# Expert layer of a two-layer block on one core: routing work three tiles ahead, and part of it moved from VectorE to GpSimd

## The chip, the cores and the metric

The kernel runs on one core of a Trainium2 chip. The metric is device time of one execution in microseconds (us). The five engines of the core (TensorE, VectorE, ScalarE, GpSimd, SyncE) each work through an own list of instructions in order and wait for each other by semaphores. In profiles they are PE (PEld is its weight load), DVE, ACT, POOL and SP.

## The reference

The input is 8192 tokens of 256 values. A gated linear-attention layer comes first; it is not touched here. Then a product-key expert layer: each token has 8 heads, each head picks 8 of 4096 experts.

```python
q = batch_norm(layernorm(x) @ w_q).reshape(b, n, 2, H, KD)           # H = 8 heads, two halves
sim = einsum('pbnhd,hkpd->pbnhk', q, keys)                           # 64 keys in each half
sx, ix = top_k(sim[0], 8);  sy, iy = top_k(sim[1], 8)
all_scores  = sx[..., :, None] + sy[..., None, :]                    # 64 candidate pairs
all_indices = ix[..., :, None] * 64 + iy[..., None, :]
scores, pk = top_k(all_scores, 8)
indices = take_along_axis(all_indices, pk)                           # 8 experts a head
h = gelu(einsum('bnd,bnhkd->bnhk', x, down_embed[indices]))
out = einsum('bnhk,bnhkd->bnd', softmax(scores) * h, up_embed[indices])
```

## The kernel before

Three stages follow each other: attention (to about 1390 us of the profile), folding of weights (to about 1420 us), and `experts` (the rest, some 2340 us), which is the one that changes.

**What `experts` does.** Nothing is gathered. The 8192 tokens are 64 tiles (m) of 128 tokens. For each tile, all 4096 experts are computed densely by matmul (`hidden`, then gelu on ScalarE into `stage`, called `gh`), and multiplied by a dense matrix of routing weights, which TensorE builds from one-hot factors (`weights`, into `ps_a`). The product (`gate` on VectorE, L1644) goes back into `gh`. It is split into a 16-bit high part (`high` on ScalarE, L1432) and the rest (`low` on GpSimd, L1381), and `combine` on TensorE multiplies both with the up table into `ps_o`. `finish` (VectorE, L1651) scales, adds the residual and hands the tile to a store.

**Routing of a tile.** `sims` (TensorE) makes the scores `ps_s`. On VectorE: `largest` (16 MAX8, L1557), `sums` (candidate sums, L61 to L65), `indices` (16 FIND_INDEX8, L1568), `best` (L1574, L1576), `places` (L1580), `marks` (the one-hot `oh` of the chosen places, L1586), `normal` (softmax denominators, L1592, L1594), `experts_of` (the reduction to expert numbers, L1599) and `routed` (L1604 to L1613: the rows `rt` of high and low expert digit and weight in two parts). GpSimd does `decode` (the code of each candidate, L1364 to L1366 and L61 to L65) and `lookup` (`oh` times code into `ohc`, L1374). ScalarE takes the exponential (`softmax_exp`, L1403), pads `rt` (`pad`), TensorE turns it (`turn`), and ScalarE spreads it into `rtt` (`turned`, L1417). From `rtt` VectorE makes one-hot pieces for each quarter c of the tile: `high_hot` (`uh`, L1631) and `low_hot` (`vl`, L1634, L1636, L1637), which feed `weights`.

**Order.** It is written out by hand: on each engine a function `period(m, ...)`, run once for each tile, has eight steps j (0 to 7), and the places of the calls in it fix what runs beside what. The period of tile m on VectorE has gate(0) to gate(7) with the one-hot pieces of tile m (and at the end the first ones of m + 1), and between them the routing of tile m + 2. TensorE does, in step j, weights(m, j), hidden(m + 1, j) and combine(m - 1, j), and in steps 5 to 7 the sims of tile m + 3. Two tiles are routed ahead of the loop. weights(m, 2c) waits for low_hot(m, c); gate(j) waits for weights(j); combine(m, 0) waits for all eight low parts of tile m. On GpSimd a low part waits for its high part alone, and so runs at whatever VectorE does then:

```python
            def period(m, it, i, first, left):
                for j in range(AG):
                    low(m, i, j)
                    if left > 2 and j == 3:
                        decode(m + 2)
                    if left > 2 and j == 5:
                        lookup(m + 2)
```

SyncE loads a tile's inputs and stores a finished tile in each period.

Of the kernel before, what the change touches and what calls it, by code (L numbers as in the profile page):

```python
# [1208 lines left out]
def experts(nc, x1_dram, x2t_dram, out, stage, res):  # L1209
# [10 lines left out]
    with ExitStack() as ctx:  # L1220
# [31 lines left out]
        eq = sb("eq", [P, FH * TOPK])  # L1252
# [24 lines left out]
        s_oh = sem("e_oh")  # L1277
        s_ohc = sem("e_ohc")
        s_ec = sem("e_ec")
        s_rt = sem("e_rt")  # L1280
        s_rtp = sem("e_rtp")
        s_tr = sem("e_tr")
        s_rtt = sem("e_rtt")
        s_oc = sem("e_oc")
# [15 lines left out]
        def later(it, i, k):  # L1300

            return it + (i + k) // 2, (i + k) % 2

# [15 lines left out]
        def _(sp):  # L1319
# [25 lines left out]
            def period(m, it, i, first, left):  # L1345
                if left > 2:
                    load_xt(m + 2, i)
                if left > 4:
                    load_xs(m + 4, i)
                load_x1(m, i)  # L1350
                if not first:
                    store(m - 1, 1 - i)

            passes(sp, period)
            store(SUBTILES - 1, 1)
# [3 lines left out]
        def _(pool):  # L1359
            def decode(m):  # L1360
# [7 lines left out]
                pairs(nc.gpsimd, code, ix[:], iy[:])  # L1368
                pool.drain()

            def lookup(m):
                pool.wait_ge(s_oh, m + 1)
                reach(pool, s_ec, m)
                nc.gpsimd.tensor_tensor(ohc[:], oh[:], code[:].rearrange("p h (o c) -> p h o c", o=1).broadcast_to(  # L1374
                    [P, FH, TOPK, CAND]), ALU.mult).then_inc(s_ohc, 1)
# [9 lines left out]
            for m in range(2):  # L1385
                decode(m)
                lookup(m)
# [12 lines left out]
        def _(act):  # L1400
# [39 lines left out]
            turned(0, 1)  # L1440

            def period(m, it, i, first, left):
                for j in range(AG):
# [3 lines left out]
                    if left > 1:  # L1447
                        if j == 0:
                            pad(m + 1)
# [3 lines left out]
                    if left > 2 and j == 4:  # L1453
                        softmax_exp(m + 2)
# [4 lines left out]
        def _(pe):  # L1459
# [72 lines left out]
            sims(2, 1, 0, 0, SIM_STEPS)  # L1532

            def period(m, it, i, first, left):
                for j in range(AG):
# [7 lines left out]
                    if not first:  # L1543
                        combine(m - 1, 1 - i, j)

            passes(pe, period)
            for j in range(AG):
                combine(SUBTILES - 1, 1, j)

        @block.vector  # L1550
        def _(dve):
# [11 lines left out]
            def indices(m, lo, hi):  # L1563
                if lo == 0:
                    reach(dve, s_ohc, m)
# [16 lines left out]
            def marks(m):  # L1582
                dve.drain()
                nc.vector.tensor_copy(posh[:], pos[:])
                dve.drain()
                nc.vector.tensor_tensor(oh[:], inner(posh[:], CAND),  # L1586
# [8 lines left out]

            def experts_of(m):

                dve.wait_ge(s_ohc, m + 1)
                nc.vector.tensor_reduce(ecode[:].rearrange("p (h k) -> p h k", k=TOPK), ohc[:], AX.X, ALU.add).then_inc(s_ec, 1)  # L1599

            def routed(m):
                dve.drain()  # L1602
                reach(dve, s_rtp, m)
                nc.vector.scalar_tensor_tensor(pf[:], ex[:], PSCALE, inner(rs[:], TOPK), ALU.mult, ALU.mult)  # L1604
                nc.vector.scalar_tensor_tensor(rt[:, 2].rearrange("p (h k) -> p h k", k=TOPK), ex[:], PSCALE,
                                               inner(rs[:], TOPK), ALU.mult, ALU.mult)
                dve.drain()
                nc.vector.tensor_scalar(eq[:], ecode[:], 1.0 / ELO, -(ELO - 1) / (2.0 * ELO), ALU.mult, ALU.add)  # L1608
                nc.vector.tensor_tensor(rt[:, 3], pf[:].rearrange("p h k -> p (h k)"), rt[:, 2], ALU.subtract)
                dve.drain()  # L1610
                nc.vector.tensor_scalar(rt[:, 0], eq[:], ROUNDER, -ROUNDER, ALU.add, ALU.add)
                dve.drain()
                nc.vector.scalar_tensor_tensor(rt[:, 1], rt[:, 0], -float(ELO), ecode[:], ALU.mult, ALU.add).then_inc(s_rt, 1)  # L1613
# [14 lines left out]
            def high_hot(m, c):  # L1628
                dve.wait_ge(s_rtt, NQ * m + c + 1)
                reach(dve, s_a, (m - 1) * AG + 2 * c + 2)  # L1630
                nc.vector.tensor_tensor(split(uh[c][:]), whole(iota), along(c, 0, EHI), ALU.is_equal)  # L1631
# [21 lines left out]
            for m in range(2):  # L1653
# [5 lines left out]
                places(m)  # L1659
                marks(m)  # L1660
                normal(m)
                experts_of(m)
                routed(m)
# [4 lines left out]
            def period(m, it, i, first, left):  # L1668
                gate(m, i, 0)
                if left > 2:  # L1670
                    largest(m + 2)
                low_hot(m, 1)
                gate(m, i, 1)
                if left > 2:
                    sums(m + 2)
                    indices(m + 2, 0, 8)
                high_hot(m, 2)
                gate(m, i, 2)
                if left > 2:
                    indices(m + 2, 8, QG)  # L1680
                low_hot(m, 2)
                gate(m, i, 3)
                if left > 2:
                    best(m + 2)
                    places(m + 2)
                high_hot(m, 3)
                gate(m, i, 4)
                low_hot(m, 3)
                if left > 2:
                    marks(m + 2)  # L1690
                gate(m, i, 5)
                if left > 2:
# [100 lines left out]
```

## Time and profile before

| | |
|---|---|
| time, median of 3 runs | 3766.24 us (3763.55 to 3766.70) |
| the profiled execution | 3764.52 us |
| its span, first to last instruction | 3762.7 us |
| DVE busy | 3470.7 us (92%) |
| PE busy | 3084.1 us (82%) |
| POOL busy | 1982.3 us (53%) |
| ACT busy | 1525.1 us (41%) |

The span holds everything that the engines do; 1.8 us of the execution's time lie outside it. Busy shares are means over three stages. Two instructions of an engine overlap a little at their ends in the records (fill and drain), so the distance from start to start is what an instruction costs in a row of them, some 0.07 us less than its duration on VectorE. L numbers are lines of the kernel before.

### The profile page before, as it was taken

Reading aid. Unit: us, or ns where it says so; the run is one execution under the profiler, and the core shown is the slowest. Engines: PE = TensorE matmul, PEld = TensorE weight load, DVE = VectorE, ACT = ScalarE, POOL = GpSimd, SP = SyncE. Lnnn points to the kernel's source line nnn. Section 1 sums busy time; section 2 is a strip of 40 time slices with the busy share of each in tenths; the row PEclk is TensorE's granted clock in tenths of the full one; section 3 lists DMA queues with packets and bytes.
Section 4 is the critical chain, followed back from the end, with each engine's and each line's share of the span. In section 5 each row is a group of like instructions: output and inputs, shape, how many; then the busy total and the mean of one; then the engine's idle time right before and its main releaser. Section 6 shows DMA issues by size and latency. Waiting matters only on the chain.

```text
span 3762.7 us, 86735 instructions
## 1 busy us (share of the span) xinstructions
PE 3084.1 (82%) x31299; PEld 2227.0 (59%) x31299; DVE 3470.7 (92%) x9165; ACT 1525.1 (41%) x2231; POOL 1982.3 (53%) x1776
## 2 busy tenths in 40 slices
PE   5888888887888576888888888888888888888888
PEld 2333333343333264777777777777777777777777
DVE  5999999999999658999999999999999999999997
ACT  3333333332323133444444444444444444444444
POOL 4666666666666203545555455554555545545454
PEclk9899989999999768999999999999999999999999
DMA  3111111111110210000000000000000000000000
GB/s 102 28 48 31 31 44 42 36 31 43 41 34 26 58 45 18 13 17 17 11 17 11 17 17 11 17 11 17 17 11 17 11 17 17 11 17 11 17 15 10
DMA packets 87814, 94.29 MB, mean 25 GB/s; under 512 B 13376, under 2 KB 80864, under 8 KB 87104
## 3 DMA queue, kind: packets, MB, share of 16 engines
q1 hardware_dynamic: 87744, 93.39, 8.2%
q8 instruction: 40, 0.66, 0.1%
q14 instruction: 30, 0.25, 0.0%
HBM read 55.60 MB, written 25.17 MB: 21 GB/s over the span
## 4 chain that ended last, share of the span: by engine, by line
DVE 40%; DVEq 10%; issue 7%; PE 5%; POOL 0%; ACT 0%; DMA 0%; POOLq 0%
DVE stage L1644 7%; DVE vl L1636 6%; DVE i L1568 5%; DVE vl L1634 5%; DVE uh L1631 4%; DVE s L1557 3%; DVEq L1635 3%; DVEq L1602 2%; DVE vl L1637 2%; DVEq L1560 2%; DVE eq L1608 2%; DVEq L1575 1%; DVE pos L1580 1%; DVE ecode L1599 1%; DVE top L1574 1%
## 5 line engine op out<-in xcount | busy, mean ns | idle before, releaser
L1381 POOL TENSOR_TENSOR gp<-stage,gp 128x512 f16<-128x512 f32 x512 | 739.0, 1443 | 1092.9 <-ACT gp L1432 1080.2
L337 POOL TENSOR_TENSOR prod<-state,q_s 128x512 f32<-128x512 f32 x512 | 660.3, 1291 | 445.7 <-DVE state L632 442.7
L1432 ACT ACTIVATE gp<-stage 128x512 f16<-128x512 f32 x512 | 322.2, 629 | 1216.8 <-DVE stage L1644 1216.8
L1496 PE MATMUL ps_h<-ext,down_t 128*128 128x128 f16 x4096 | 768.3, 228 | 1.5 <-issue 1.5
L1497 PE MATMUL ps_h<-ext,down_t 128*128 128x128 f16 x4096 | 769.2, 228 | 0.0
L1495 PE MATMUL ps_h<-ext,down_t 128*128 128x128 f16 x4096 | 766.8, 228 | 0.7 <-ACT stage L1423 0.6
L632 DVE TENSOR_TENSOR_SCAN state<-fb,carry,kv 128x512 f32<-128x512 f32 x512 | 650.7, 1274 | 19.6 <-POOL prod L337 19.6
L1521 PE MATMUL ps_o<-up_s,gp 128*128 128x256 f16 x2048 | 575.5, 281 | 98.3 <-POOL gp L1381 98.1
L796 PE MATMUL o_ps<-prod,red 128*128 128x512 f32 x1024 | 571.0, 641 | 98.8 <-DVE og L569 96.7
L1522 PE MATMUL ps_o<-up_s,gp 128*128 128x256 f16 x2048 | 572.6, 280 | 0.0
L1523 PE MATMUL ps_o<-up_s,gp 128*128 128x256 f16 x2048 | 570.5, 279 | 0.0
L1511 PE MATMUL ps_a<-vl,uh 128*128 128x64 f16 x8192 | 332.5, 195 | 265.5 <-DVE vl L1637 265.4
L1511 PEld LDWEIGHTS ps_a<-vl,uh 128*128 128x128 f16 x8192 | 303.4, 99 | 318.3 <-DVE vl L1637 175.0
L1495 PEld LDWEIGHTS ps_h<-ext,down_t 128*128 128x128 f16 x4096 | 420.1, 103 | 22.9 <-ACT stage L1423 1.3
L1496 PEld LDWEIGHTS ps_h<-ext,down_t 128*128 128x128 f16 x4096 | 420.6, 103 | 21.6
L1497 PEld LDWEIGHTS ps_h<-ext,down_t 128*128 128x128 f16 x4096 | 421.5, 103 | 1.6 <-issue 1.6
L622 DVE TENSOR_TENSOR kv<-vb,k_s 128x512 f32<-128x512 f32 x512 | 350.5, 687 | 70.7 <-PE vb L788 47.0
L1644 DVE SCALAR_TENSOR_TENSOR stage<-ps_a,scl,stage 128x512 f32<-128x512 f32 x512 | 380.8, 744 | 2.4 <-PE ps_a L1511 2.3
L1423 ACT ACTIVATE stage<-ps_h,scl 128x512 f32<-128x512 f32 x512 | 347.1, 678 | 12.8 <-PE ps_h L1497 12.1
L1636 DVE TENSOR_TENSOR vl<-vl,rtt 128x1024 f16<-128x1024 f16 x256 | 321.0, 1254 | 21.7 <-issue 2.7
L1631 DVE TENSOR_TENSOR uh<-iota,rtt 128x2048 f16<-128x2048 f16 x256 | 311.0, 1215 | 0.0
L796 PEld LDWEIGHTS o_ps<-prod,red 128*128 128x128 f32 x1024 | 207.6, 207 | 174.5 <-DVE og L569 66.9
(221 smaller groups left out, 5452.5 us busy)
## 6 DMA issues: line engine op xcount, KB each, us to landing
v_s<-v_p SPq DMA_DIRECT2D x192, 64.0 KB, 2.0
x_in<-in_L_attn_x SPq DMA_DIRECT2D x16, 512.0 KB, 3.9
x_res<-in_L_attn_x SPq DMA_DIRECT2D x16, 512.0 KB, 3.9
x2t_dram<-x2t SPq DMA_DIRECT2D x16, 512.0 KB, 3.0
x_dram<-x SPq DMA_DIRECT2D x16, 512.0 KB, 4.0
exs<-x2t_dram SPq DMA_DIRECT2D x64, 128.0 KB, 2.1
ext<-x2t_dram SPq DMA_DIRECT2D x64, 128.0 KB, 2.0
ex<-x_dram SPq DMA_DIRECT2D x64, 128.0 KB, 2.1
```

The source lines that it names most:

```text
L337: nc.gpsimd.tensor_tensor(prod[:, u % NPROD, :], state[:, u % NS, :], q_s[b][:, u // D, :], ALU.mult).then_inc(s_prod, 1)
L632: nc.vector.tensor_tensor_scan(state[:, u % NS, :], fb[:], kv[:, u % 2, :], carry[b][:, u:u + 1], ALU.mult, ALU.add).then_inc(s_scan, 1)
L796: nc.tensor.matmul(o_ps[:], red[:, u % D, :], prod[:, u % NPROD, :], start=u % D == 0, stop=u % D == D - 1).then_inc(s_red, 1)
L1381: nc.gpsimd.tensor_tensor(gp[i][:, 1, :, ts], gh[i][:, j], gp[i][:, 0, :, ts], ALU.subtract).then_inc(s_gl, 1)
L1495: nc.tensor.matmul(out_k, down_t[:, 0, c, l, :], xt[i][:, 0, c, :], start=c == 0, stop=False)
L1496: nc.tensor.matmul(out_k, down_t[:, 0, c, l, :], xt[i][:, 1, c, :], start=False, stop=False)
L1497: last = nc.tensor.matmul(out_k, down_t[:, 1, c, l, :], xt[i][:, 0, c, :], start=False, stop=c == EG - 1)
L1511: last = nc.tensor.matmul(to, uh[c][:, p, :], vl[c][:, part, p, :].rearrange("p (b l) -> p b l", l=ELO), start=part == 0, stop=part == 1)
L1521: nc.tensor.matmul(ps_o[:, 0:E], gp[i][:, 0, l, :], up_s[:, 0, l, :], start=l == 0, stop=False)
L1522: nc.tensor.matmul(ps_o[:, 0:E], gp[i][:, 0, l, :], up_s[:, 1, l, :], start=False, stop=False)
L1523: last = nc.tensor.matmul(ps_o[:, 0:E], gp[i][:, 1, l, :], up_s[:, 0, l, :], start=False, stop=l == ELO - 1)
L1644: nc.vector.scalar_tensor_tensor(gh[i][:, j], ps_a[j % 2][:].rearrange("p b n l -> p l (b n)"), scl[:, 8:9], gh[i][:, j], ALU.mult, ALU.mu ...
```

## The change

1. Routing on VectorE runs three tiles ahead instead of two. Its parts get other places in the period: `finish` moves from step 7 to behind gate(0), and is for tile m - 2; `experts_of` (of tile m + 2, marked in the period before) stands behind gate(2); `indices` is cut in three; `marks` stands at the end. Three tiles are routed ahead of the loop.
2. `routed` goes from VectorE to GpSimd as nine small instructions. VectorE keeps only the weight `pf`, which `normal` makes.
3. `lookup` is cut in two halves of 640 columns; they stand around low(0).
4. A low part also waits for a one-hot piece of VectorE: low(j) for low_hot(j/2 + 1) where j is even, for high_hot((j + 1)/2 + 1) where j is odd (semaphores `s_oc`, `s_uh`).
5. `combine` runs one step later: combine(m - 1, j - 1) in step j, and the last one in front of weights(0) of the next period.
6. `sims`, `pad` and `softmax_exp` move accordingly.

```diff
+            def lookup(m, half):
+                if half == 0:
+                    pool.wait_ge(s_oh, m + 1)
+                    reach(pool, s_ec, m)
...
+            def routed(m):
+                pool.wait_ge(s_ec, m + 1)
+                pool.wait_ge(s_pf, m + 1)
+                reach(pool, s_rtp, m)
...
-            def low(m, i, j):
+            def low(m, i, j, left):
 
                 pool.wait_ge(s_gp, m * AG + j + 1)
+                if left > 1 or j < 5:
+                    if j % 2:
+                        pool.wait_ge(s_uh, NQ * m + (j + 1) // 2 + 2)
+                    else:
+                        pool.wait_ge(s_oc, NQ * m + j // 2 + 2)
...
             def period(m, it, i, first, left):
-                for j in range(AG):
-                    low(m, i, j)
-                    if left > 2 and j == 3:
-                        decode(m + 2)
-                    if left > 2 and j == 5:
-                        lookup(m + 2)
+                if left > 2:
+                    lookup(m + 2, 0)
+                low(m, i, 0, left)
+                if left > 2:
+                    lookup(m + 2, 1)
+                low(m, i, 1, left)
+                if left > 2:
+                    routed(m + 2)
+                low(m, i, 2, left)
+                low(m, i, 3, left)
+                if left > 3:
+                    decode(m + 3)
+                for j in range(4, AG):
+                    low(m, i, j, left)
...
             def period(m, it, i, first, left):
+                if not early(m):
+                    combine(m - 2, i, AG - 1)
                 for j in range(AG):
                     weights(m, j)
...
-                    if left > 3:
-                        sims(m + 3, *later(it, i, 3), SIM_AT[j], SIM_AT[j + 1])
+                    if left > 4:
+                        sims(m + 4, *later(it, i, 4), SIM_AT[j], SIM_AT[j + 1])
                     if left > 1:
                         hidden(m + 1, *later(it, i, 1), j)
-                    if not first:
-                        combine(m - 1, 1 - i, j)
+                    if j and not first:
+                        combine(m - 1, 1 - i, j - 1)
```

Three places show how the order moves. On VectorE, the end of a period before (the last one-hot piece of low_hot(m + 1, 0), experts_of, gate(7), finish, routed; ISA and REGISTER_ALU rows belong to waits):

```order
L1637 TENSOR_TENSOR vl<-vl,rtt 128x1024
L1599 TENSOR_REDUCE ecode<-ohc 128x64 [waits e_ohc]
L1644 SCALAR_TENSOR_TENSOR stage<-ps_a,scl,stage 128x512 [waits e_a]
L1649 ISA [waits e_o]
L1298 REGISTER_ALU [waits e_x11]
L1651 SCALAR_TENSOR_TENSOR ey<-ps_o,scl,ex 128x256 [waits e_st]
L1604 SCALAR_TENSOR_TENSOR pf<-ex,rs 128x64 [waits e_rtp]
L1605 SCALAR_TENSOR_TENSOR rt<-ex,rs 128x64
L1608 TENSOR_SCALAR eq<-ecode 128x64
L1609 TENSOR_TENSOR rt<-pf,rt 128x64
L1611 TENSOR_SCALAR rt<-eq 128x64
L1613 SCALAR_TENSOR_TENSOR rt<-rt,ecode 128x64
```

and the same place now:

```order
L1680 TENSOR_TENSOR vl<-vl,rtt 128x1024
L1687 SCALAR_TENSOR_TENSOR stage<-ps_a,scl,stage 128x512 [waits e_a]
L1635 CAST posh<-pos 128x64
L1302 REGISTER_ALU
L1638 TENSOR_TENSOR oh<-posh,iotac 128x1280 [waits e_ohc]
L1672 REGISTER_ALU
L1674 TENSOR_TENSOR uh<-iota,rtt 128x2048 [waits e_a,e_rtt]
```

The reduction, finish and the rows of `routed` are gone from here, and `marks` (L1635, L1638) came.

On VectorE, from gate(2) to gate(3), before:

```order
L1644 SCALAR_TENSOR_TENSOR stage<-ps_a,scl,stage 128x512 [waits e_a]
L1568 MAX_INDEX i<-s,ps_s 128x8 x8
L1634 TENSOR_TENSOR vl<-iotav,rtt 128x1024
L1636 TENSOR_TENSOR vl<-vl,rtt 128x1024
L1637 TENSOR_TENSOR vl<-vl,rtt 128x1024
```

and now:

```order
L1687 SCALAR_TENSOR_TENSOR stage<-ps_a,scl,stage 128x512 [waits e_a]
L1654 ISA
L1656 TENSOR_REDUCE ecode<-ohc 128x64 [waits e_rt,e_ohc]
L1619 MAX_INDEX i<-s,ps_s 128x8 x3
L1677 TENSOR_TENSOR vl<-iotav,rtt 128x1024
L1679 TENSOR_TENSOR vl<-vl,rtt 128x1024
L1680 TENSOR_TENSOR vl<-vl,rtt 128x1024
```

The reduction waits here for both halves of the lookup, and five of the eight searches of an index went behind gate(3).

On GpSimd, around low(4) to the lookup, before:

```order
L65 TENSOR_TENSOR code<-ix,iy 128x8x4
L1379 REGISTER_ALU
L1381 TENSOR_TENSOR gp<-stage,gp 128x32x16 [waits e_gp]
L1379 REGISTER_ALU
L1381 TENSOR_TENSOR gp<-stage,gp 128x32x16 [waits e_gp]
L1298 REGISTER_ALU [waits e_oh]
L1374 TENSOR_TENSOR ohc<-oh,code 128x1280 [waits e_ec]
```

and now, from the start of the period (lookup, low(0), lookup, low(1), start of routed):

```order
L1385 TENSOR_TENSOR ohc<-oh,code 128x640 [waits e_ec]
L1408 ISA
L1413 ISA [waits e_gp]
L1415 TENSOR_TENSOR gp<-stage,gp 128x32x16 [waits e_oc]
L1385 TENSOR_TENSOR ohc<-oh,code 128x640
L1408 REGISTER_ALU
L1411 REGISTER_ALU [waits e_gp]
L1415 TENSOR_TENSOR gp<-stage,gp 128x32x16 [waits e_uh]
L1392 TENSOR_TENSOR held_p<-held_q 128x1 [waits e_rtp,e_pf,e_ec]
L1393 CAST rt<-pf 128x64
L1394 TENSOR_SCALAR eh<-ecode 128x64
```

The lookup stands first in the period and in halves, and each low part has a wait for a piece of VectorE's besides its high part.

## Rows read from the trace of the kernel before

**Rows 1.** Windows: length, busy us of PE, PEld, DVE, ACT, POOL, PEclk, DMA share, GB/s.
```profile
2500.00:3000.00 500.00, 421.95 (x5976) 363.79 (x5973) 485.74 (x1618) 233.05 (x343) 258.73 (x237) 0.95 0.05 15
```
**Rows 2.** Timeline, DVE, gate(0) to gate(3): start us, us, instruction.
```profile
2508.72 0.75 DVE L1644 SCALAR_TENSOR_TENSOR stage<-ps_a,scl,stage 128x512 f32<-128x512 f32 x1
...
2511.50 0.67 DVE L1634 TENSOR_TENSOR vl<-iotav,rtt 128x1024 f16<-128x1024 f16 x1
...
2513.46 0.75 DVE L1644 SCALAR_TENSOR_TENSOR stage<-ps_a,scl,stage 128x512 f32<-128x512 f32 x1
...
2518.21 0.08 DVE L1568 MATCH_VALUE_LOAD i<-s,ps_s 128x8 f32 x1
...
2519.81 0.93 DVE L1634 TENSOR_TENSOR vl<-iotav,rtt 128x1024 f16<-128x1024 f16 x1
...
2522.02 0.74 DVE L1644 SCALAR_TENSOR_TENSOR stage<-ps_a,scl,stage 128x512 f32<-128x512 f32 x1
```
**Rows 3.** Timeline, DVE, low_hot of the next tile to the next gate(0).
```profile
2533.47 0.99 DVE L1634 TENSOR_TENSOR vl<-iotav,rtt 128x1024 f16<-128x1024 f16 x1
2534.53 2.97 DVE L1636 TENSOR_TENSOR vl<-vl,rtt 128x1024 f16<-128x1024 f16 x1
...
2538.99 1.47 DVE L1599 TENSOR_REDUCE ecode<-ohc 128x64 f32<-128x1280 f32 x1
2540.38 0.73 DVE L1644 SCALAR_TENSOR_TENSOR stage<-ps_a,scl,stage 128x512 f32<-128x512 f32 x1
2541.04 0.47 DVE L1651 SCALAR_TENSOR_TENSOR ey<-ps_o,scl,ex 128x256 f32<-128x256 f32 x1
2541.61 0.23 DVE L1604 SCALAR_TENSOR_TENSOR pf<-ex,rs 128x64 f32<-128x64 f32 x1
...
2542.05 1.01 DVE L1608 TENSOR_SCALAR eq<-ecode 128x64 f32<-128x64 f32 x1
...
2543.72 1.23 DVE L1631 TENSOR_TENSOR uh<-iota,rtt 128x2048 f16<-128x2048 f16 x1
2544.86 0.74 DVE L1644 SCALAR_TENSOR_TENSOR stage<-ps_a,scl,stage 128x512 f32<-128x512 f32 x1
```
**Rows 4.** Timeline, POOL: beside Rows 3, and two instructions ahead of the loop.
```profile
2533.87 3.08 POOL L1374 TENSOR_TENSOR ohc<-oh,code 128x1280 f32<-128x1280 f16 x1
...
2541.86 1.15 POOL L1381 TENSOR_TENSOR gp<-stage,gp 128x512 f16<-128x512 f32 x1 [3.34 <-ACT gp L1432]
...
1430.68 0.38 POOL L1365 TENSOR_SCALAR ix<-i 128x64 f32<-128x64 uint32 x1
...
1434.61 2.63 POOL L1374 TENSOR_TENSOR ohc<-oh,code 128x1280 f32<-128x1280 f16 x1 [2.10 <-DVE oh L1586]
```
**Rows 5.** Timeline, PE: combine(0) and weights(1); weights(4), and weights(0) of the next period.
```profile
2506.92 0.28 PE L1521 MATMUL ps_o<-up_s,gp 128*128 128x256 f16 x1 [1.97 <-POOL gp L1381]
...
2508.24 0.63 PE L1511 MATMUL ps_a<-vl,uh 128*128 128x64 f16 x16
...
2522.16 1.03 PE L1511 MATMUL ps_a<-vl,uh 128*128 128x64 f16 x16 [2.16 <-DVE vl L1637]
...
2539.71 0.63 PE L1511 MATMUL ps_a<-vl,uh 128*128 128x64 f16 x16
```
**Rows 6.** Windows, before and behind the wait of 2.16 us of Rows 5 (columns as in Rows 1).
```profile
2513.60:2519.85 6.25, 6.25 (x104) 5.88 (x104) 6.16 (x42) 2.73 (x5) 1.98 (x2) 1.00 0.00 0
...
2522.16:2525.40 3.24, 3.24 (x41) 3.24 (x42) 3.17 (x27) 1.21 (x2) 1.89 (x3) 0.50 0.00 0
```
**Rows 7.** Timeline, DVE: second tile ahead of the loop, first gate, gate(0) of tiles 62, 63.
```profile
1440.59 0.23 DVE L1557 MAX8 s<-ps_s 128x8 f32<-128x64 f32 x1
...
1460.72 0.75 DVE L1644 SCALAR_TENSOR_TENSOR stage<-ps_a,scl,stage 128x512 f32<-128x512 f32 x1
...
3704.35 0.74 DVE L1644 SCALAR_TENSOR_TENSOR stage<-ps_a,scl,stage 128x512 f32<-128x512 f32 x1
...
3729.42 0.74 DVE L1644 SCALAR_TENSOR_TENSOR stage<-ps_a,scl,stage 128x512 f32<-128x512 f32 x1
```

More of the change, by code:

```diff
@@ L1452, in period @@
                         gelu(m + 1, 1 - i, j)
-                    if left > 2 and j == 4:
-                        softmax_exp(m + 2)
+                    if left > 3 and j == 5:
+                        softmax_exp(m + 3)
+                    if left > 2 and j == 7:
+                        pad(m + 2)
             passes(act, period)
@@ L1532, in _ @@
             sims(2, 1, 0, 0, SIM_STEPS)
+            sims(3, 1, 1, 0, SIM_STEPS)
             def period(m, it, i, first, left):
+                if not early(m):
+                    combine(m - 2, i, AG - 1)
                 for j in range(AG):
@@ L1651, in finish @@
                 nc.vector.scalar_tensor_tensor(y[i][:], ps_o[:, 0:E], scl[:, 9:10], x1[i][:], ALU.mult, ALU.add).then_inc(s_y, 1)
-            for m in range(2):
+            for m in range(3):
                 largest(m)
@@ L1659, in _ @@
                 places(m)
+                normal(m)
                 marks(m)
-                normal(m)
-                experts_of(m)
-                routed(m)
+                if m < 2:
+                    experts_of(m)
             high_hot(0, 0)
@@ L1669, in period @@
                 gate(m, i, 0)
-                if left > 2:
-                    largest(m + 2)
+                if not early(m):
+                    finish(m - 2, *later(it, i, -2))
+                if left > 3:
+                    largest(m + 3)
                 low_hot(m, 1)
                 gate(m, i, 1)
-                if left > 2:
-                    sums(m + 2)
-                    indices(m + 2, 0, 8)
+                if left > 3:
+                    indices(m + 3, 0, 8)
+                    sums(m + 3)
                 high_hot(m, 2)
@@ L1679, in period @@
                 if left > 2:
-                    indices(m + 2, 8, QG)
+                    experts_of(m + 2)
+                if left > 3:
+                    indices(m + 3, 8, 11)
                 low_hot(m, 2)
                 gate(m, i, 3)
-                if left > 2:
-                    best(m + 2)
-                    places(m + 2)
+                if left > 3:
+                    indices(m + 3, 11, QG)
                 high_hot(m, 3)
                 gate(m, i, 4)
+                if left > 3:
+                    best(m + 3)
                 low_hot(m, 3)
-                if left > 2:
-                    marks(m + 2)
                 gate(m, i, 5)
-                if left > 2:
-                    normal(m + 2)
+                if left > 3:
+                    places(m + 3)
                 if left > 1:
@@ L1696, in period @@
                 gate(m, i, 6)
+                if left > 3:
+                    normal(m + 3)
                 if left > 1:
                     low_hot(m + 1, 0)
-                if left > 2:
-                    experts_of(m + 2)
                 gate(m, i, 7)
-                if not first:
-                    finish(m - 1, *later(it, i, -1))
-                if left > 2:
-                    routed(m + 2)
+                if left > 3:
+                    marks(m + 3)
                 if left > 1:
@@ L1709, in _ @@
             passes(dve, period)
+            finish(SUBTILES - 2, SUBTILES // 2 - 1, 0)
             finish(SUBTILES - 1, SUBTILES // 2 - 1, 1)
```

67 lines of the change are left out of this document (40 added, 27 removed).

## The prediction

> **What bounds the kernel now.** I read the busy shares by window first. In 500 us of the expert loop VectorE is busy for 485.74 us and TensorE for 421.95 us at a mean granted clock of 0.95 [rows 1]. The timeline of VectorE says what that means: from one gate(0) at 2508.72 to the next at 2544.86 [rows 2, 3], 36.14 us, each instruction starts where the one before it ends. VectorE waits for nobody, and the loop is as long as its list. The same rows show that the list is longer than its work. The one-hot pieces of low_hot take 1.96 us when they are left alone (2511.50 to 2513.46) [rows 2], but 5.52 us at 2533.47 to 2538.99 [rows 3], because their second instruction needs 2.97 us. It starts at 2534.53, while GpSimd is in its lookup from 2533.87 to 2536.95 [rows 4], and ends some 0.55 us after it. It was locked out. The instruction at 2542.05 takes 1.01 us and ends at 2543.06, 0.05 us behind a low part that ran from 2541.86 to 2543.01 [rows 3, 4]. So a VectorE instruction with two operands in SBUF, or a fast one-operand form, waits for a GpSimd instruction that is under way. Gates (one operand in PSUM) and searches run beside GpSimd at their usual length.
>
> The Trainium skill (SBUF — State Buffer, the section on its physical sides) says that the two engines share a port pair as a lock for a whole instruction; by that, a stall ends with the other's instruction, and the trace agrees, with 2.97 us for one piece where three alone take 1.96.
>
> **The change, part by part, for one period.**
>
> *Stalls on VectorE.* In the period of rows 2 and 3 they are 3.56 us (5.52 less 1.96), 0.8 us at 2542.05, and 0.26 us at 2519.81 (0.93 against 0.67) [rows 2, 3], with some hundredths elsewhere: 4.7 us. Now a low part (1.15 us [rows 4]) starts when a one-hot piece has ended, and what follows such a piece on VectorE is a gate of 0.66 us and searches or reductions; the lookup (2.63 us undisturbed [rows 4], 1.33 a half) lies beside `largest` and the first indices. Nearly all of the 4.7 us goes.
>
> *Routing rows.* `routed` runs from 2541.61 to 2543.72, 2.11 us [rows 3], of which 0.8 is the stall; pf stays, some 0.25 us. VectorE saves 1.05 us. GpSimd gets nine small instructions, by the decode's 0.38 us undisturbed [rows 4] at most 3.4 us, and it is idle for nearly half of the window [rows 1]; the result is needed a period later.
>
> VectorE's own work is then 36.14 - 4.7 - 1.05 = 30.4 us. If it alone counted, that would be the period. It is not, since TensorE's order now binds in the second half.
>
> *First part, gate(0) to the end of low_hot(2): VectorE leads.* Before, 2508.72 to 2522.02, 13.30 us [rows 2]. Off: the stall of 0.26, and five searches that move behind gate(3), 1.00 us (eight take 2518.21 to 2519.81 [rows 2]). On: finish 0.5 (0.57 with a drain, 2541.04 to 2541.61), and experts_of 1.39 (2538.99 to 2540.38) [rows 3]. Sum 13.9 us. New stalls: the second half of the lookup starts when low(0) ends, 1.2 us behind low_hot(1), and ends at 2.5 us, while `sums` start at 0.66 + 1.6 = 2.3 us: 0.2 us. The nine small instructions start behind experts_of and meet low_hot(2), three pieces, each held by one small instruction of 0.1 to 0.3 us: 0.6 us. With them 14.7 us. Bounds: 13.9 without any, and 15.9 if the reduction is held by low(1) as well (its form never met GpSimd in this trace; as it reads one operand, I take none).
>
> *Second part, low_hot(2) to the next gate(0): TensorE leads.* weights(4) waits for low_hot(2); from there to weights(0) TensorE went without a wait from 2522.16 to 2539.71, 17.55 us [rows 5]. The first 3.24 us of it were at a granted clock of 0.50, that is 1.2 GHz [rows 6], after an idle time of 2.16 us [rows 5]; at 2.4 GHz half of it is saved, so 16.0 us. The change puts one more combine into this stretch, the eighth one in front of weights(0): 1.32 us (2506.92 to 2508.24 [rows 5]). With the last weights to its gate, 0.66 us (2539.71 to 2540.38 [rows 3, 5]), and 0.05 for the semaphore, 18.05 us. VectorE has 16.4 us of work there (2522.02 to 2544.86, 22.84 us, less 4.4 stall, 1.05 routed, 1.96 finish and experts_of, plus 1.00 searches). So it waits 1.6 us, and stalls of up to 1.6 us by decode or low(2) in this part cost nothing. The exponential, which ScalarE now makes one step later, is wanted by `normal` behind gate(6), and `sims` of tile m + 4 wait for indices behind gate(3); both lie in this part, under the same 1.6 us. If TensorE's cover were gone they would cost what they take.
>
> *The clock.* Two steps of TensorE (weights, hidden, combine) take 6.25 us at the full clock [rows 6]. weights(2) waits for low_hot(1), which ends 5.2 us behind the start of gate(0) (2.78 to the end of `largest` [rows 2], finish 0.5, 1.96). Steps 2 and 3 are done at 11.5 us, and weights(4) waits for low_hot(2) until 14.7 us. That is 3.2 us, longer than the waits before, of 1.97 and 2.16 us [rows 5]. The mean of 0.95 [rows 1] is 10% of a period at half speed, 3.6 us, so before one such wait in a period was followed by a stretch at the lower clock. Before, VectorE covered it. Now it falls on weights(4) and hidden(4), the leading chain. I charge 1.35 us a period: half of 3.4 us, less what of the stretch lies still in the wait. Bounds 0 and 1.7 us.
>
> The Trainium skill (TensorE: Matmul & The Clock Gate, HAM oscillation) says that a long wait of TensorE in a loop lets its clock fall in each pass; by it the sum is the one with 1.35 us, and the trace agrees with one stretch a period [rows 6].
>
> Period: 14.7 + 18.05 + 1.35 = **34.1 us**, against 36.19 (1460.72 to 3704.35 over 62 periods [rows 7]).
>
> *Ahead of the loop* one more tile is routed and nothing covers it. The second tile took from 1440.59 to the first gate, 20.1 us [rows 7], with 4.2 us of one-hot pieces; without `routed` (1.3) some 11 to 14 us remain. `normal` now stands ahead of `marks` and waits for ScalarE. I take 13.5 us: first gate at 1474.2. *After it* 61 full periods instead of 62, one light one of 25.1 us (3704.35 to 3729.42 [rows 7]), the last two as before (3762.7 - 3704.35 = 58.35 us), and 1 us for the combine that is left over.
>
> Sum: 1474.2 + 61 x 34.1 + 25.1 + 58.35 + 1 = 3638.8 us of span, and 1.8 us outside it (profiled time less span): **3640 us**. The profiled execution, 3764.5 us, lies 1.7 us under the median of 3766.24, which is nothing beside the rest. SyncE's DMAs are the same in number; the store of a tile goes out a period later, off the chain.
>
> **The rivals.**
>
> *TensorE keeps its clock.* The wait of 3.2 us comes out shorter, or falls so that the clock stays. For it: the wait of 1.97 us [rows 5] was followed by no slow stretch, and the full clock stood where TensorE had just worked without a break [rows 6]. Against: this one is longer. Then the period is 32.75 us: 3640 - 61 x 1.35 = 3558 us.
>
> *The collisions move rather than go* (the change does only part of what it says). The reduction is held by low(1), the small instructions hold low_hot(2) longer, or the decode reaches gate(5) late. With 1 us more in the first part, 35.1 us a period, 3700 us.
>
> *Slower: GpSimd falls behind.* Its list is in order, and each low part now waits for a piece of VectorE's. If decode and the nine small instructions, beside one-hot pieces, take so long that a low part starts only when its quiet gap is over, it meets the next piece, holds it for about 0.9 us, and all later ones follow. With eight low parts that is 30.4 + 8 = 38.4 us a period: 1474.2 + 61 x 38.4 + 84.45 + 1.8 = 3903 us. It decides where the period passes 36.1 us, that is where GpSimd is late by more than about 2 us in five of eight gaps. Against it: its work is 8 x 1.15 + 2.66 + some 3 + 3.4 = 18 us of 34. The Trainium skill (GPSIMD Engine Reference, Engine selection) advises VectorE for elementwise work because GpSimd is about twice as slow; by it the move of `routed` is a loss, and 3903 us is what it gives if the lateness counts. No row shows it late.
>
> **The numbers.** The forecast, 3640 us, has a chance of 0.6 (own range 3610 to 3670); the kept clock 0.18 (3530 to 3600); moved collisions 0.15 (3670 to 3730); GpSimd behind 0.05; something that I don't see which leaves the time as it was 0.02. A range from 3550 to 3700 leaves out some 0.07 below and 0.12 above. A measurement of this kernel tells 0.2%, 7.5 us, from no change. Faster 0.93, same 0.02, slower 0.05.
>
> **What would show it.** Right: low_hot pieces at 0.6 to 0.7 us each and no 2.97; periods of about 34 us; VectorE idle ahead of gate(0), released by `ps_a`; TensorE waiting some 3 us ahead of weights(4), with a granted clock of 0.50 behind it in most periods. Wrong: VectorE without idle time (it still leads); low parts that start during one-hot pieces; PEclk of 1.00 throughout; a wait of experts_of for `ohc`.

## The result, and the profile after

The changed kernel takes 3624.3 us (median of 4 runs, 3622.16 to 3626.34) against 3766.3 us: a ratio of 0.9624, 95% interval 0.9608 to 0.9641. The forecast was 3640 us, its range 3550 to 3700. The profiled execution took 3624.16 us with a span of 3622.3 us.

Lines L13xx to L16xx are now those of the changed kernel: gate L1687, high_hot L1674, low_hot L1677 to L1680, the `ex` of `best` L1627, cast of the places L1635, reduction L1656, lookup L1385, routed L1392 to L1404, low L1415, weights L1558, combine L1568 to L1570. First, two starts on VectorE: gate(0) of the first tile and of tile 61.

```profile
1475.76 0.75 DVE L1687 SCALAR_TENSOR_TENSOR stage<-ps_a,scl,stage 128x512 f32<-128x512 f32 x1
...
3537.72 0.74 DVE L1687 SCALAR_TENSOR_TENSOR stage<-ps_a,scl,stage 128x512 f32<-128x512 f32 x1
```

These give 61 periods of 33.80 us, where it was 36.19 [rows 7]. The account against the span of before: 15.0 us more ahead of the loop (1475.76 less 1460.72), 145.5 us less in its 61 periods, and 9.9 us less behind it (84.6 against 94.5, since one full period became a light one): 140.4 us, the difference of the spans. Single periods are not alike: a typical one takes 33.9 to 34.0 us, and about one in ten takes 32.4.

The window of rows 1 now, in which VectorE is busy for 464.29 us instead of 485.74 and TensorE for 448.10 instead of 421.95; and one typical period on VectorE, from gate(3) to gate(3):

```profile
2500.00:3000.00 500.00, 448.10 (x6415) 388.86 (x6412) 464.29 (x1639) 256.07 (x372) 291.41 (x402) 0.96 0.05 16
```
```profile
2502.51 0.79 DVE L1680 TENSOR_TENSOR vl<-vl,rtt 128x1024 f16<-128x1024 f16 x1
2503.22 0.74 DVE L1687 SCALAR_TENSOR_TENSOR stage<-ps_a,scl,stage 128x512 f32<-128x512 f32 x1
...
2507.48 1.10 DVE L1627 TENSOR_TENSOR ex<-top 128x64 f32<-128x64 f32 x1
...
2512.38 1.73 DVE L1674 TENSOR_TENSOR uh<-iota,rtt 128x2048 f16<-128x2048 f16 x1
...
2517.80 0.75 DVE L1687 SCALAR_TENSOR_TENSOR stage<-ps_a,scl,stage 128x512 f32<-128x512 f32 x1 [0.35 <-PE ps_a L1558]
...
2523.18 0.75 DVE L1687 SCALAR_TENSOR_TENSOR stage<-ps_a,scl,stage 128x512 f32<-128x512 f32 x1 [1.56 <-PE ps_a L1558]
...
2533.18 1.47 DVE L1656 TENSOR_REDUCE ecode<-ohc 128x64 f32<-128x1280 f32 x1
...
2537.25 0.74 DVE L1687 SCALAR_TENSOR_TENSOR stage<-ps_a,scl,stage 128x512 f32<-128x512 f32 x1
```

The 2.97 us piece of rows 3 is gone. VectorE now waits twice in a period for TensorE, 1.56 us ahead of gate(0) and 0.35 ahead of gate(7). It is still held in places, by late GpSimd work. GpSimd in the same period:

```profile
2500.71 0.19 POOL L1392 TENSOR_TENSOR held_p<-held_q 128x1 f32<-128x1 f32 x1 [0.89 <-DVE ecode L1656]
...
2504.99 1.27 POOL L1404 TENSOR_TENSOR rt<-ecode,el 128x64 f16<-128x64 f32 x1
2506.23 2.27 POOL L1415 TENSOR_TENSOR gp<-stage,gp 128x512 f16<-128x512 f32 x2
2508.47 0.19 POOL L1373 TENSOR_TENSOR held_p<-held_q 128x1 f32<-128x1 f32 x1
...
2511.87 1.16 POOL L1415 TENSOR_TENSOR gp<-stage,gp 128x512 f16<-128x512 f32 x1 [0.31 <-issue]
...
2532.68 1.16 POOL L1415 TENSOR_TENSOR gp<-stage,gp 128x512 f16<-128x512 f32 x1 [1.67 <-DVE uh L1674]
```

The nine instructions of `routed` take 5.5 us (2500.71 to 2506.26). low(2) and low(3) then run back to back, some 3 us behind the piece low(2) waited for. They hold `ex` (1.10 us, where it takes 0.23 when left alone). The decode comes after them, and behind it low(4), at 2511.87, which is under way when `uh` starts at 2512.38 and holds it (1.73 us against 1.21). The reduction at 2533.18 runs beside low(1) at its usual 1.47 us.

TensorE, from weights(4), with the first matmul of combine(3) and of combine(4), and weights(0) of the next period; then the window of the slow stretch:

```profile
2503.43 0.64 PE L1558 MATMUL ps_a<-vl,uh 128*128 128x64 f16 x16 [2.52 <-DVE vl L1680]
...
2505.98 0.42 PE L1568 MATMUL ps_o<-up_s,gp 128*128 128x256 f16 x1
...
2511.42 0.27 PE L1568 MATMUL ps_o<-up_s,gp 128*128 128x256 f16 x1
...
2522.42 0.63 PE L1558 MATMUL ps_a<-vl,uh 128*128 128x64 f16 x16
```
```profile
2504.65:2508.10 3.45, 3.45 (x26) 2.85 (x24) 3.38 (x14) 1.87 (x3) 3.30 (x4) 0.51 0.00 0
```

It waits 2.52 us ahead of weights(4), starts at 2.4 GHz, and 1.2 us later falls to 1.2 GHz for 3.4 us. Nine periods in ten have this stretch; those of 32.4 us do not. One of those comes two periods later, with the same wait and the full clock behind it:

```profile
2571.41 0.64 PE L1558 MATMUL ps_a<-vl,uh 128*128 128x64 f16 x16 [2.52 <-DVE vl L1680]
```
```profile
2572.67:2576.12 3.45, 3.45 (x47) 2.76 (x45) 3.38 (x14) 1.87 (x3) 3.30 (x4) 1.00 0.00 0
```

So the length of the wait alone doesn't decide; what else does stays open. From gate(0) to gate(3) both kinds of period take 14.07 us; from gate(3) to the next gate(0) it is 18.3 us without the stretch and 19.9 with it (medians).

### The profile page after: what moved, and what is told of

The parts are those of the page before. It is cut to its first block, busy times and chain, and to the rows that moved or that the text cites. A ratio compares the mean times of both kernels' runs of the same rounds, so it can differ in the third digit from the quotient of the medians.

```text
span 3622.3 us, 88015 instructions
## 1 busy us (share of the span) xinstructions
PE 3062.3 (85%) x31299; PEld 2222.9 (61%) x31299; DVE 3238.4 (89%) x8845; ACT 1533.8 (42%) x2229; POOL 2035.4 (56%) x2416
## 4 chain that ended last, share of the span: by engine, by line
PE 31%; DVE 22%; issue 5%; DVEq 2%; POOL 0%; ACT 0%; POOLq 0%
PE ps_s L1521 4%; PE ps_a L1558 4%; DVE i L1619 4%; PE ps_o L1568 4%; PE ps_o L1569 4%; PE ps_o L1570 4%; PE ps_h L1544 3%; PE ps_h L1543 3%; DVE s L1608 3%; PE ps_h L1542 3%; DVE vl L1680 3%; DVE uh L1674 3%; DVE ecode L1656 2%; DVE vl L1677 2%; DVE stage L1687 2%
## 5 line engine op out<-in xcount | busy, mean ns | idle before, releaser
L1415 POOL TENSOR_TENSOR gp<-stage,gp 128x512 f16<-128x512 f32 x512 | 592.1, 1161 | 789.7 <-DVE vl L1680 410.2
L1568 PE MATMUL ps_o<-up_s,gp 128*128 128x256 f16 x2048 | 573.7, 280 | 3.7 <-POOL gp L1415 2.2
L1570 PE MATMUL ps_o<-up_s,gp 128*128 128x256 f16 x2048 | 569.3, 278 | 0.0
L1558 PE MATMUL ps_a<-vl,uh 128*128 128x64 f16 x8192 | 330.1, 195 | 229.4 <-DVE vl L1680 227.8
L1687 DVE SCALAR_TENSOR_TENSOR stage<-ps_a,scl,stage 128x512 f32<-128x512 f32 x512 | 380.2, 743 | 103.4 <-PE ps_a L1558 103.1
L1558 PEld LDWEIGHTS ps_a<-vl,uh 128*128 128x128 f16 x8192 | 301.3, 99 | 272.7 <-DVE vl L1680 144.6
L1674 DVE TENSOR_TENSOR uh<-iota,rtt 128x2048 f16<-128x2048 f16 x256 | 344.8, 1347 | 0.0
L788 PE MATMUL vb<-v_s,sel 96*128 96x512 bf16 x512 | 208.3, 407 | 81.7 <-DVE kv L622 77.3
```

The lines of the kernel that those rows point to most:

```text
L1558: last = nc.tensor.matmul(to, uh[c][:, p, :], vl[c][:, part, p, :].rearrange("p (b l) -> p b l", l=ELO), start=part == 0, stop=part == 1)
L1568: nc.tensor.matmul(ps_o[:, 0:E], gp[i][:, 0, l, :], up_s[:, 0, l, :], start=l == 0, stop=False)
L1570: last = nc.tensor.matmul(ps_o[:, 0:E], gp[i][:, 1, l, :], up_s[:, 0, l, :], start=False, stop=l == ELO - 1)
```

## The experiments

All kernels are edits of the changed one unless said. The kernel before ran beside them at 3763.6 to 3765.6 us.

**Is it the clock? e1** gives TensorE something to do in its wait, **e2** puts useful work there.

```diff
# e1: ahead of weights(m, 4)
+                    if j == 4:
+                        pe.wait_ge(s_g, m * AG + 3)
+                        for k in range(14):
+                            nc.tensor.matmul(ps_a[0][:, 0].rearrange("p a b -> p (a b)"), ...)
# e2: ahead of weights(m, 4), and not behind it
+                    if j == 4:
+                        if not first:
+                            combine(m - 1, 1 - i, 3)
+                        if left > 1:
+                            hidden(m + 1, *later(it, i, 1), 4)
...
-                    if left > 1:
+                    if left > 1 and j != 4:
                         hidden(m + 1, *later(it, i, 1), j)
-                    if j and not first:
+                    if j not in (0, 4) and not first:
                         combine(m - 1, 1 - i, j - 1)
```

> Fourteen matmuls of 256 columns (about 1.5 us at the full clock), whose result nobody reads, stand in TensorE's wait ahead of weights(4). Theory A (TensorE paces the second part of the period, and its fall to 1.2 GHz behind this wait costs some 1.5 us in most periods): no low-clock stretch is left, all periods come to the 32.4 us that the changed kernel shows where no such stretch falls, about 3535 us. Rival B (the period is VectorE's list with what collisions are left, the clock falls in a time that something else covers): 3624 us as the changed kernel, or a little more for the added matmuls.

> In step 4, combine and hidden stand ahead of weights(4) in place of behind it: 2.65 us of real work go into TensorE's wait. Theory A: the second part on TensorE falls from 18.3 to 15.7 us, under VectorE's 16.4 us and some collisions, and the clock stays; 14.1 + about 17 us = 31 us a period, about 3455 us. Rival B (VectorE's list already sets the period): no change, 3624 us. Rival C (hidden(4) there waits for ScalarE's gelu(2), so weights(4) comes late): 3550 us or more, with a new wait of TensorE ahead of hidden(4).

Measured: e1 3540.39 us (ratio 0.9403, 0.9387 to 0.9418), e2 3547.01 us (0.9417, 0.9401 to 0.9433). Periods are of 32.35 to 32.45 us in both, which is what the changed kernel takes in periods without the stretch. The window 2500 to 3000 of e1:

```profile
2500.00:3000.00 500.00, 469.44 (x6930) 409.59 (x6928) 486.77 (x1705) 264.58 (x389) 302.52 (x417) 1.00 0.05 16
```

And the table of waits of e2, 2000 to 3400 (us in total, times, longest):

```profile
PE ps_a L1558 <- DVE vl L1685: 131.6, 87, 1.7
...
DVE stage L1692 <- PE ps_a L1558: 2.3, 2, 1.2
```

Fourteen matmuls whose result nobody reads make the kernel 84 us faster, as the clock stays at 1.00. In e2 TensorE's longest wait in this window is 1.7 us, and the stretch comes in four of the 61 periods only. VectorE then hardly waits for TensorE at all, and is again the bound. That was missed for e2, where 3455 us were expected: the clock stays, as Theory A has it, but VectorE's list is 32.4 us and not 31; the wait ahead of hidden(4) that Rival C names does not appear. What VectorE's list holds beyond its work, in e2:

```profile
2503.09 1.10 DVE L1632 TENSOR_TENSOR ex<-top 128x64 f32<-128x64 f32 x1
...
2507.99 1.73 DVE L1679 TENSOR_TENSOR uh<-iota,rtt 128x2048 f16<-128x2048 f16 x1
...
2513.81 0.68 DVE L1640 CAST posh<-pos 128x64 f16<-128x64 uint32 x1
```

**What leads, then? e5** lengthens VectorE's second part (gate(6) on), which should cost nothing under TensorE's cover.

```diff
                 gate(m, i, 6)
+                for h in range(12):
+                    nc.vector.max(scr[:, h, :], cand[:, h % FH, :])
```

> The changed kernel with twelve more MAX8 of 20 columns on VectorE behind gate(6), in the second part, about 1.1 us a period, whose result nobody reads. Theory A (in the changed kernel TensorE with its slow stretch paces the second part, and VectorE waits 1.56 + 0.35 us there): at most the periods without a slow stretch grow, 3624 to 3640 us. Rival B (VectorE's list sets the period in the changed kernel too): + 61 x 1.1 us, 3690 us.

Measured 3628.79 us (0.9642, 0.9626 to 0.9658). The wait of VectorE for TensorE from 2000 to 3400, in e5 and in the changed kernel:

```profile
DVE stage L1688 <- PE ps_a L1559: 17.8, 35, 0.6
```
```profile
DVE stage L1687 <- PE ps_a L1558: 65.7, 75, 1.6
```

1.1 us of unused work a period would be 67 us on a leading engine; it cost 4.5. It went into the wait (17.8 us instead of 65.7), and the rest into the few periods without a stretch, which now take 33.3 to 33.4. So in the typical period TensorE leads this part.

**The eighth combine. e7** undoes part 5 alone.

```diff
-                if not early(m):
-                    combine(m - 2, i, AG - 1)
...
-                    if j and not first:
-                        combine(m - 1, 1 - i, j - 1)
+                    if not first:
+                        combine(m - 1, 1 - i, j)
```

> Part 5 undone: combine(m - 1, j) in step j again, none in front of weights(0). Theory A2 (the eighth combine of 1.32 us in the second part is what lets TensorE's slow stretch show; VectorE with its collisions needs 18.3 us there): the clock still falls in the same wait, but TensorE needs 18.3 us with it, about as much as VectorE: 32.4 to 32.7 us a period, 3540 to 3560 us. Rival E (the delay is needed, since combine(0) would wait for low(7)): TensorE waits ahead of combine(0) as before and the time is 3624 us or more.

Measured 3543.33 us (0.9413, 0.9397 to 0.9428), periods of 32.3 to 32.6, with the slow stretch still in 19 of the 61. Its waits:

```profile
PE ps_o L1568 <- POOL gp L1415: 47.8, 32, 1.6
...
DVE stage L1684 <- PE ps_a L1558: 2.7, 12, 0.2
```

The time is the expected one, the clock is not: TensorE now waits 1.6 to 2.2 us ahead of weights(4) instead of 2.52, and two periods in three have no stretch. Those with it take 32.6 us against 32.35 to 32.4, so without that combine TensorE's second part nearly fits under VectorE's even at the lower clock. combine(0) waits for low(7) instead, 47.8 us in all, and that lies beside VectorE's first part. So part 5 loses 81 us in this order, by the combine itself and by the stretch that comes with it; this run doesn't tell the two apart. Nor is it the longer wait that brings the stretch here: it followed waits of 1.98 to 2.00 us and none of those of 2.16.

**The waits of the low parts. e3** takes them away; **e8** puts them alone into the kernel before.

```diff
# e3
-                if left > 1 or j < 5:
-                    if j % 2:
-                        pool.wait_ge(s_uh, NQ * m + (j + 1) // 2 + 2)
-                    else:
-                        pool.wait_ge(s_oc, NQ * m + j // 2 + 2)
```

(e8 adds these lines, and the signal of `uh`, to the kernel before.)

> The changed kernel without the waits of the low parts for one-hot pieces. Theory A: collisions in the second part stay under TensorE's 2 us of slack, those in the first part (lookup's second half or a low part against low_hot(1) and low_hot(2), 0.5 to 1.5 us) count: 34.3 to 35.3 us a period, 3650 to 3710 us. Rival B: all of the 4.7 us of stalls of before come back and all count: 36 us a period and more, 3760 us. Rival D (the waits bring nothing, the other order alone did it): 3624 us within 8.

> The kernel before, with the waits of the low parts for one-hot pieces and nothing else of the change. Theory F (the low parts' collisions, 0.95 + 0.8 + 0.5 us of the 4.7, go; the lookup's 2.3 us in one piece stay): about 34 to 34.5 us a period, 3625 to 3665 us. Rival D (without the new places the waits bring nothing: the low parts collide elsewhere, or combine(0), which now waits for low(7) behind the last one-hot piece, holds TensorE): 3740 us or more.

Measured: e3 3660.34 us (0.9723, 0.9706 to 0.9739), periods of 34.3 us. e8 3749.48 us (0.9958, 0.9944 to 0.9972), periods of 35.8 us. The held pieces of e3 in one period, and its wait for TensorE:

```profile
2499.59 1.49 DVE L1674 TENSOR_TENSOR vl<-vl,rtt 128x1024 f16<-128x1024 f16 x1
...
2504.20 2.18 DVE L1669 TENSOR_TENSOR uh<-iota,rtt 128x2048 f16<-128x2048 f16 x1
...
2509.47 1.45 DVE L1672 TENSOR_TENSOR vl<-iotav,rtt 128x1024 f16<-128x1024 f16 x1
```
```profile
DVE stage L1682 <- PE ps_a L1553: 0.8, 4, 0.3
```

Three more pieces are held, by 0.8 to 1.0 us each, 2.5 us a period; VectorE leads and the slow stretch is harmless. The waits are worth 36 us in the new order. In e8 they bring 14 us, where 100 to 140 were expected. Low parts still hold three pieces a period, by some 0.5 us each; one of them, and the low part beside it:

```profile
2524.73 1.75 DVE L1637 TENSOR_TENSOR uh<-iota,rtt 128x2048 f16<-128x2048 f16 x1
```
```profile
2524.25 1.16 POOL L1387 TENSOR_TENSOR gp<-stage,gp 128x512 f16<-128x512 f32 x1 [0.27 <-issue]
```

And the largest stall is not theirs:

```profile
2528.34 2.97 DVE L1642 TENSOR_TENSOR vl<-vl,rtt 128x1024 f16<-128x1024 f16 x1
```
```profile
2527.68 3.09 POOL L1375 TENSOR_TENSOR ohc<-oh,code 128x1280 f32<-128x1280 f16 x1
```
```profile
PE ps_o L1527 <- POOL gp L1387: 171.0, 40, 4.3
```

The undivided lookup still holds that piece, which takes 2.97 us. combine(0) now waits 4.3 us for low(7), which runs later, but VectorE still leads. So the waits need the new places, 14 us without them and 36 with them. The places need the waits less: without them (e3) some 105 of the 142 us are there. No run halves or moves the lookup alone, so what each of the two does is not shown.

**The rows of `routed`. e4** puts them back on VectorE, behind gate(4). **e10** is e2 with them on GpSimd, but a period later, behind the lookup's first half.

```diff
# e4 (VectorE; the calls on GpSimd are gone)
                 gate(m, i, 4)
+                if left > 2:
+                    routed(m + 2)
# e10 (GpSimd; pf in two buffers, pad a step of the next period)
                     lookup(m + 2, 0)
+                if left > 1 and not first:
+                    routed(m + 1, 1 - i)
                 low(m, i, 0, left)
```

> The rows that went to GpSimd go back to VectorE (six instructions, some 1.1 us), behind gate(4), in the second part. Theory A: TensorE paces that part, VectorE has about 1.9 us of idle time there, so the time stays: 3615 to 3635 us. Rival B (VectorE's list sets the period): + 61 x 1.1 us, about 3690 us.

> The kernel with combine and hidden ahead of weights(4), and besides the routing rows on GpSimd one period later, right behind the lookup's first half, where VectorE does largest (pf in two buffers, pad in step 1). Theory G (with the clock kept VectorE's list and its collisions set the period, 30.3 + 2.1 us; 1.5 us of the collisions come from low(2) and low(3) being late behind the routing rows): 30.9 to 31.4 us a period, 3455 to 3490 us. Rival H (TensorE paces at 32.4 us also with the clock kept): 3547 us as that kernel.

Measured: e4 3614.45 us (0.9599, 0.9583 to 0.9615), e10 3541.94 us (0.9411, 0.9396 to 0.9427). In e4 `ex` is back at 0.23 to 0.31 us and `uh` at 1.21, while the first of the rows on VectorE is held itself. In e10 low(2) and low(3) are on time, but low(0) and the second half of the lookup, which now stand behind the rows, are late, and that half meets `sums`:

```profile
2535.01 0.71 DVE L1639 CAST rt<-pf 128x64 f16<-128x64 f32 x1
```
```profile
2516.95 1.42 DVE L62 TENSOR_TENSOR cand<-s 128x32 f32<-128x32 f32 x1
```
```profile
2516.91 1.41 POOL L1385 TENSOR_TENSOR ohc<-oh,code 128x640 f32<-128x640 f16 x1
```

(The first fence is e4, the others are e10.) So the move of part 2 saved VectorE 1.05 us of own work and gave 1.4 us back in stalls, both in the part that TensorE leads. Undoing it is some 10 us faster, little beside the 95% intervals, which overlap. 7 us of it lie in the first part, which takes 13.96 us a period instead of 14.07, as nothing holds the last piece of low_hot(2) any more. e10 missed, with 3455 to 3490 expected, and is no better than e2: the first part grew by 1.1 us (to 15.16) and the second shrank by as much (to 17.24), so the stalls moved.

**Both together. e11** is e2 with the rows on VectorE behind gate(3) and its searches, where no low part is under way; **e12** also moves the cast of the places to behind `normal`; **e13** also does in step 6 what e2 does in step 4.

```diff
# e13 against e12
-                    if j == 4:
+                    if j in (4, 6):
                         if not first:
-                            combine(m - 1, 1 - i, 3)
+                            combine(m - 1, 1 - i, j - 1)
                         if left > 1:
-                            hidden(m + 1, *later(it, i, 1), 4)
+                            hidden(m + 1, *later(it, i, 1), j)
...
-                    if left > 1 and j != 4:
+                    if left > 1 and j not in (4, 6):
                         hidden(m + 1, *later(it, i, 1), j)
-                    if j not in (0, 4) and not first:
+                    if j not in (0, 4, 6) and not first:
                         combine(m - 1, 1 - i, j - 1)
```

> combine(m - 1, 3) and hidden(m + 1, 4) ahead of weights(4) as in e2, and the rows of routed back on VectorE, this time behind gate(3) and its five searches, where low(2) has ended and low(3) still waits for the next one-hot piece. Theory A (with the clock kept, VectorE's list with its held instructions is the period): in e2 the held ones were 0.87 us (ex of best), 0.52 (uh), 0.48 (cast of the places) and 0.12, 2.0 us in all over 30.4. Here low(2), low(3) and decode are on time, so only the cast's 0.48 stays, and routed costs 1.05 plus some 0.15 for its drains: 32.1 us a period against 32.4, 3529 us. Theory B (TensorE's order leads as soon as VectorE's list is under 32.4): VectorE waits for ps_a, 3545 us. Theory C (the collisions only move): VectorE without waits, as many held instructions as in e2, 3560 us or more.

> e11 with the cast of the places moved from behind gate(7), where low(6) runs, to behind normal (gate(6)), where no low part should be under way. Theory A: the cast takes 0.20 us instead of 0.6 to 0.7 and a drain of some 0.1 goes: 31.5 us a period, 3493 us, and no instruction of VectorE is held any more. Theory B: as e11, with more waiting for ps_a. Theory C: low(5) or low(6) holds another instruction for the same half us, as e11.

> e12 with the same order in step 6 as in step 4: combine(m - 1, 5) and hidden(m + 1, 6) stand ahead of weights(6). In e11 and e12 a slow stretch of TensorE came back, now behind a wait of 1.8 to 1.9 us ahead of weights(6), where e2 had waited a little less. Theory A (that wait costs the clock, and the clock alone holds e11 and e12 up): no wait of over 1 us is left on TensorE, granted clock 0.99 or 1.00, VectorE waits for nobody; its list is 30.4 us, 1.2 for routed with its drains, and some 0.4 that uh and oh are still held: 32.0 us a period, 3520 us. Theory B (TensorE's order itself is too long once VectorE's list is under 32.4): clock kept, but VectorE still waits for ps_a by a us or more, 3550 to 3575 us. Theory C: the stretch comes back behind another wait, about as e12, 3572 us.

e11 and e12 missed: 3581.61 us (0.9511, 0.9496 to 0.9527) and 3572.19 us (0.9485, 0.9469 to 0.9501), where 3529 and 3493 were expected. e11 has periods of 32.2 us, as expected, and of 33.7. The second kind has this on TensorE, weights(6), and behind it:

```profile
2490.76 0.69 PE L1537 MATMUL ps_a<-vl,uh 128*128 128x64 f16 x16 [1.92 <-DVE vl L1674]
```
```profile
2491.20:2494.60 3.40, 3.40 (x22) 1.57 (x19) 3.40 (x20) 2.84 (x4) 1.86 (x3) 0.50 0.00 0
```

The shorter list made this wait longer (1.8 to 1.9 us in nearly every period of e11, 1.7 in e2), and the stretch came back behind it in a little more than half of the periods; in the others the same wait was followed by none. e13 fills that wait too: 3512.91 us (0.9330, 0.9315 to 0.9346), periods of 31.9 to 32.1, as expected. In its waits from 2000 to 3400 VectorE's wait for TensorE no longer appears. That no wait of over 1 us would be left on TensorE was wrong: a stretch remains behind the wait of 2.41 us ahead of weights(2) in 24 of the 61 periods, with nothing on VectorE waiting behind it:

```profile
2472.30 0.64 PE L1537 MATMUL ps_a<-vl,uh 128*128 128x64 f16 x16 [2.41 <-DVE vl L1675]
```
```profile
2472.30:2476.50 4.20, 4.20 (x47) 3.88 (x48) 4.13 (x25) 1.21 (x2) 2.53 (x2) 0.59 0.00 0
```

e13 is the fastest of all, 3.1% under the changed kernel (3512.91 / 3624.3). The cast's move in it is worth little: `oh` is held instead, 1.81 us against 1.49.

## Why the prediction was right

*Stalls on VectorE.* Right that the stalls of before would go. "Nearly all of the 4.7 us" was too much, since new ones came: with the clock kept (e1, e2) VectorE's list runs without a wait and takes 32.4 us, 2.0 more than the 30.4 of the text. The rows of e2 name them, by what each takes beyond its time when left alone: `ex` 0.87, `uh` 0.52, the cast of the places 0.48, one `vl` 0.1. So the rival of the moved collisions came true for 2.0 of the 4.7 us, by the late decode that it names among others, but nearly all in the second part, where its price lay in the first.

*First part.* 14.7 us predicted; from 2523.18 to 2537.25 it took 14.07. The 13.9 of work were right. The charge of 0.6 for collisions of low_hot(2) was too high: one piece took 0.79 instead of 0.69. `sums` lost 0.1 us to the lookup's second half (its first instruction took 0.34 instead of 0.23), where 0.2 was charged, and the reduction was not held, as taken.

*The nine small instructions.* At most 3.4 us predicted, 5.5 measured. This is the term that was most off, and it was bounded from the decode in a place where nothing else ran, at 0.38 us each. Beside one-hot pieces single ones took 0.8 to 1.27 us: VectorE holds GpSimd as well. The kernel before had shown it, in the same decode instruction beside a `uh` that ran from 2524.83 to 2526.04:

```profile
2524.85 1.42 POOL L1365 TENSOR_SCALAR ix<-i 128x64 f32<-128x64 uint32 x1
```

They hurt little where the prediction looked (low_hot(2)), and more behind it. The Trainium skill (GPSIMD Engine Reference, Engine selection) keeps elementwise work on VectorE, as GpSimd is about twice as slow on operations with two inputs; on those with one input it puts GpSimd at about the line rate. Here the same rows cost some 1.05 us on VectorE and 5.5 us on GpSimd, where three of the nine instructions have two inputs, so the trace agrees with the advice, and the loss is larger than that factor. A one-input instruction of 64 columns that is left alone took 0.37 us on GpSimd (L1394 in e10) and 0.19 on VectorE (L1645 in e11), so at this size the line rate doesn't show.

*Second part.* TensorE leads it, as predicted, but only with the stretch: 18.05 + 1.35 = 19.4 us predicted, 19.96 measured (2503.22 to 2523.18). The clock's term was too small. The stretch begins 1.2 us behind the wait and lies on the chain in full, so it costs half of 3.4 us, 1.7, which was the upper bound given. The other 0.2 us is the step from the start of gate(3) to weights(4) (2503.22 to 2503.43), which the sum left out. The last term, 0.66 us from weights to gate, was misread: 2540.38 in rows 3 is gate(7), and 2539.71 in rows 5 is weights(0). In place it is 0.76 us (2522.42 to 2523.18), so with its 0.05 for the semaphore the text was near by luck. That VectorE's stalls in this part are covered was right (e5, and the small price of `ex` and `uh`), but the cover is the stretch. The text gave VectorE 1.6 us of idle time without it; VectorE's list takes 18.3 us here and not 16.4, which leaves none.

*The clock.* Right that the clock would fall behind this wait and that it would count. The stretch came in nine periods of ten, behind a wait of 2.52 us, not 3.2, since the first part is 0.6 us shorter. The rival of the kept clock is what the tenth period shows, and e1 gives its time: 3540 us, where the text worked out 3558. It is VectorE's 32.4 us that bounds there and not TensorE's 32.75.

*Sum.* First gate 1475.76 against 1474.2; periods 33.80 against 34.1; tail 84.6 against 84.45. The text's own figures for the first gate, 20.1 less 4.2 and 1.3, give 14.6 us for the added tile and not "11 to 14"; 15.0 was measured. The error of 16 us is the period's 0.3 x 61, some 18, less these 1.5. The 0.3 is what two misses of opposite sign leave, a first part too long by 0.6 and a second too short by some 0.5, and then one period in ten of 32.4. That the forecast came so near is in part luck.

*Slower, GpSimd behind.* It happened at low(2), low(3) and, behind the decode, low(4): three of eight, too few to decide. (Eight holds of 0.9 us are 7.2 us and not the 8 of the text, which gives 37.6 us a period and 3854 us; the forecast doesn't rest on it.)

## What to carry to other kernels

Where two engines take turns in leading, a wait that costs nothing by itself can cost what comes behind it: here 2.5 us of idle TensorE, covered in full, cost 1.6 us later in nine of ten periods (33.96 against 32.37), and unused matmuls in the wait won 84 us. When one engine's list gets shorter, look for the next wait that grows (e11), before counting the gain. Work moved to an idle engine is only free if nothing behind it in that engine's list has to run at a set place of another engine's list; time it beside what will run with it, and not where it is left alone.

## What was not expected of the hardware

The prediction took it that some VectorE forms are held by a GpSimd instruction and others not, and the rows bear it out. Held here: `ex`, a subtraction of two operands in SBUF (1.10 us instead of 0.23), the one-hot pieces, and a cast of 64 columns, which reads one operand (0.68 in e2, 0.20 when left alone). Not held: gates (0.74 us as before), searches, the reduction over 1280 columns (1.47 us). What the text had not reckoned with is that the hold goes the other way too: on GpSimd the last of `routed`, 64 columns, took 1.27 us beside `uh` and 0.32 us in e10 without it.

```profile
2515.51 0.32 POOL L1404 TENSOR_TENSOR rt<-ecode,el 128x64 f16<-128x64 f32 x1
```

Not expected either: the same wait of TensorE was followed by the clock's fall in some periods and not in others, in the changed kernel (2.52 us) and in e11 (1.82 to 1.92 us). No run here shows what decides.
